# Last feed forward as eight row units in a pipeline, and entmax's powers moved from GpSimd to ScalarE, in a fused eight-block network

## What was changed

In the last feed forward the work is cut in eight units of 128 rows (u = sequence and half). x, turned to rows, and the weighted biases are accumulated in banks 6 and 7 ahead of the experts, ScalarE copies the sums out as each unit's first term, and each unit is then 8 multiply-adds on VectorE into that term; the outer gate is folded into the expert weights. Unit u uses banks 2(u mod 3) and the next, VectorE alternates between the second half of unit u and the first half of unit u+1, and each finished unit is stored by itself. The exponential of the router's softmax is released ahead of the top-two selection.

In the L1 feed forward both powers become Ln and Exp on ScalarE, the 16 short scans become two over the whole tile (a zero in the multiplier restarts each group), and several VectorE instructions are fused. The keys and values of the L2 attention are projected by TensorE and copied by ScalarE while entmax runs, and so is the product with Win1. GpSimd has no part in this stage any more. The rest of the diff, left out here, shifts the counts that later waits look for and the set-up of constants.

```diff
         if k == 2:
             e.wait_ge(s["ln_out"], LN_L2X + b + 1)
-        pe_project(e, s, m, k, b, *(m.W(7, "W" + n) for n in (wq, wk, wv)), src_q, src_kv)
+            e.matmul(m.bank[2 * b][:, 0:N], m.W(7, "W" + wq), src_q, start=True, stop=True,
+                     skip_group_check=True).then_inc(s["p_made"], 1)
+        else:
+            pe_project(e, s, m, k, b, *(m.W(7, "W" + n) for n in (wq, wk, wv)), src_q, src_kv)
...
+        if k == 2:
+            e.wait_ge(s["p_made"], 12 + b + 1)
+            e.activation(m.t_kT[b][:, 0:N], m.bank[2 * b][:, 0:N], ACT.Identity, bias=m.W(7, "bq")).then_inc(s["p_kept_act"], 1)
+        else:
+            act_project(e, s, m, k, b, m.W(7, "b" + names[0]), m.W(7, "b" + names[1]))
...
+UNITS3F = B * NT
+
+
+def gates3(m, half):
+    return m.t_w[0][0:E3, half * BANK:(half + 1) * BANK]
+
+
+def pe_experts(e, s, m, u):
+    b, t = divmod(u, NT)
+    for j in range(2):
+        if u >= 3 and j == 0:
+            e.wait_ge(s["m3_read"], u - 2)
+        if u >= 3 and j == 1:
+            e.wait_ge(s["m3_out"], u - 2)
+        e.matmul(m.bank[2 * (u % 3) + j][:, :], m.xn[b][:, t * P:(t + 1) * P], m.W(9, "expert_w")[:, j * BANK:(j + 1) * BANK],
+                 start=True, stop=True, skip_group_check=True).then_inc(s["m3_made"], 1)
...
         made.then_inc(s["m1_logits"], 1)
+    for b in range(B):
+        b1 = m.bank[2 * b + 1]
+        e.matmul(b1[:, 0:N], m.W(7, "Wk"), m.ctx[b], start=True, stop=True, skip_group_check=True)
+        for t in range(NT):
+            made = e.matmul(b1[:, N + t * P:N + (t + 1) * P], m.ctx[b][:, t * P:(t + 1) * P], m.W(7, "Wv"), start=True,
+                            stop=True, skip_group_check=True)
+        made.then_inc(s["p_made"], 1)
+    for b in range(B):
+        e.wait_ge(s["p_kept_act"], 8 + b + 1)
+        e.matmul(m.bank[2 * b + 1][0:R1, 0:N], m.W(7, "Win1"), m.xn[b], start=True, stop=True, skip_group_check=True)
...
-        b0, b1 = m.bank[2 * b], m.bank[2 * b + 1]
+        b0 = m.bank[2 * b]
         aT = m.t_w[b][0:E1, 0:N]
         e.wait_ge(s["m1_a_kept"], b + 1)
         e.matmul(b0[0:R1, 0:N], m.W(7, "C1")[0:E1, :], aT, start=True, stop=True, skip_group_check=True)
-        e.matmul(b0[0:R1, N:2 * N], m.W(7, "C2")[0:E1, :], aT, start=True, stop=True, skip_group_check=True)
-        e.matmul(b1[0:R1, 0:N], m.W(7, "Win1"), m.xn[b], start=True, stop=True, skip_group_check=True).then_inc(s["m1_made"], 1)
+        e.matmul(b0[0:R1, N:2 * N], m.W(7, "C2")[0:E1, :], aT, start=True, stop=True,
+                 skip_group_check=True).then_inc(s["m1_made"], 1)
...
-            made = e.matmul(m.bank[2 * b][:, t * E3:(t + 1) * E3], m.xn[b][:, t * P:(t + 1) * P], m.W(9, "gate_w"),
+            u = b * NT + t
+            made = e.matmul(m.bank[7][:, u * E3:(u + 1) * E3], m.xn[b][:, t * P:(t + 1) * P], m.W(9, "gate_w"),
                             start=True, stop=True, skip_group_check=True)
         made.then_inc(s["m3_logits"], 1)
+    for u in range(2):
+        pe_experts(e, s, m, u)
+    for half in range(2):
+        if half:
+            e.wait_ge(s["m3_lowered"], 1)
+        for i in range(4):
+            b, t = divmod(4 * half + i, NT)
+            e.matmul(m.bank[6 + half][:, i * P:(i + 1) * P], m.x[b][:, t * P:(t + 1) * P], m.ident, start=(i == 0), stop=False,
+                     skip_group_check=True)
     e.wait_ge(s["m3_gate"], 1)
-    for b in range(B):
-        for t in range(NT):
-            i = b * NT + t
-            made = e.transpose(m.bank[2 * b][0:E3, t * P:(t + 1) * P], m.router[0][:, i * E3:(i + 1) * E3], m.ident)
+    for half in range(2):
+        for i in range(4):
+            u = 4 * half + i
+            made = e.transpose(m.bank[4 + half][0:E3, i * P:(i + 1) * P], m.router[0][:, u * E3:(u + 1) * E3], m.ident)
         made.then_inc(s["m3_turned"], 1)
-    for t in range(NT):
-        for j in range(2):
-            for b in range(B):
-                if t == 0:
-                    e.wait_ge(s["m3_gt"], b + 1)
-                else:
-                    e.wait_ge(s["m3_out"], b + 1)
-                e.matmul(m.bank[2 * b + j][:, :], m.xn[b][:, t * P:(t + 1) * P], m.W(9, "expert_w")[:, j * BANK:(j + 1) * BANK],
-                         start=True, stop=True, skip_group_check=True).then_inc(s["m3_made"], 1)
-        for b in range(B):
-            gT = m.t_w[b][0:E3, BANK:BANK + N]
-            e.wait_ge(s["m3_read"], 4 * t + b + 1)
-            e.matmul(m.bank[2 * b][:, 0:P], gT[:, t * P:(t + 1) * P], m.W(9, "expert_b")[0:E3, :], start=True, stop=True,
-                     skip_group_check=True)
-            e.transpose(m.bank[2 * b + 1][:, 0:P], m.x[b][:, t * P:(t + 1) * P], m.ident).then_inc(s["m3_last"], 1)
+    for half in range(2):
+        e.wait_ge(s["m3_gt"], half + 1)
+        for i in range(4):
+            made = e.matmul(m.bank[6 + half][:, i * P:(i + 1) * P], gates3(m, half)[:, i * P:(i + 1) * P],
+                            m.W(9, "expert_b")[0:E3, :], start=False, stop=True, skip_group_check=True)
+        made.then_inc(s["m3_based"], 1)
+    for u in range(2, UNITS3F):
+        pe_experts(e, s, m, u)
...
+    factor, delta, root = m.router_stat[2], m.router[6], m.router[7]
+    e.wait_ge(s["m1_var"], 1)
+    e.activation(factor, m.router_stat[1], ACT.Ln, bias=m.eps, scale=1.0 / E1).then_inc(s["m1_factor"], 1)
+    e.wait_ge(s["m1_factor"], 1)
+    e.activation(factor, factor, ACT.Exp, bias=m.log_half, scale=-0.5).then_inc(s["m1_factor"], 1)
+    for b in range(B):
+        e.wait_ge(s["p_made"], 8 + b + 1)
+        e.activation(m.t_kT[b][:, N:2 * N], m.bank[2 * b + 1][:, 0:N], ACT.Identity, bias=m.W(7, "bk"))
+        e.activation(m.t_kT[b][:, 2 * N:3 * N], m.bank[2 * b + 1][:, N:2 * N], ACT.Copy).then_inc(s["p_kept_act"], 1)
+    e.wait_ge(s["m1_delta"], 1)
+    e.activation(root, delta, ACT.Ln, bias=m.floor).then_inc(s["m1_root"], 1)
+    e.wait_ge(s["m1_root"], 1)
+    e.activation(root, root, ACT.Exp, scale=0.5).then_inc(s["m1_root"], 1)
...
     e.wait_ge(s["m3_lowered"], 1)
-    e.activation(m.router[0][:, 0:B * NT * E3], m.router[0][:, 0:B * NT * E3], ACT.Exp).then_inc(s["m3_exped"], 1)
-    for b in range(B):
-        e.wait_ge(s["m3_turned"], b + 1)
-        e.activation(m.t_w[b][0:E3, BANK:BANK + N], m.bank[2 * b][0:E3, 0:N], ACT.Copy).then_inc(s["m3_gt"], 1)
+    e.activation(m.router[0][:, 0:B * NT * E3], m.router[2][:, 0:B * NT * E3], ACT.Exp).then_inc(s["m3_exped"], 1)
+    for half in range(2):
+        e.wait_ge(s["m3_turned"], half + 1)
+        e.activation(gates3(m, half), m.bank[4 + half][0:E3, :], ACT.Copy).then_inc(s["m3_gt"], 1)
+    for b in range(B):
+        e.wait_ge(s["m3_based"], b // 2 + 1)
+        e.activation(m.t_w[b][:, 2 * BANK:2 * BANK + N], m.bank[6 + b // 2][:, b % 2 * N:(b % 2 + 1) * N],
+                     ACT.Copy).then_inc(s["m3_gt"], 1)
...
-    e.tensor_scalar(stat, stat, 1.0 / E1, None, ALU.mult).then_inc(s["dve_link"], 1)
+    e.memset(split(ones, n)[:, :, 0:1], 0.0)
+    e.wait_ge(s["dve_link"], link.next())
+    e.scalar_tensor_tensor(out=split(z, n), in0=stretch(stat, E1), scalar=-1.0 / E1, in1=split(z, n), op0=ALU.mult,
+                           op1=ALU.add).then_inc(s["dve_link"], 1)
+    e.wait_ge(s["dve_link"], link.next())
+    e.tensor_tensor(square, z, z, ALU.mult).then_inc(s["dve_link"], 1)
+    e.wait_ge(s["dve_link"], link.next())
+    e.tensor_reduce(stat, split(square, n), AX.X, ALU.add).then_inc(s["m1_var"], 1)
+    e.wait_ge(s["m1_factor"], 2)
...
     e.tensor_tensor(square, ordered, ordered, ALU.mult).then_inc(s["dve_link"], 1)
-    e.wait_ge(s["dve_link"], link.next())
-    for t in range(n):
-        cols = slice(t * E1, (t + 1) * E1)
-        e.tensor_tensor_scan(mean[:, cols], ones[:, cols], ordered[:, cols], 0.0, ALU.mult, ALU.add)
-        done = e.tensor_tensor_scan(meansq[:, cols], ones[:, cols], square[:, cols], 0.0, ALU.mult, ALU.add)
-    done.then_inc(s["dve_link"], 1)
-    e.wait_ge(s["dve_link"], link.next())
-    e.tensor_tensor(split(mean, n), split(mean, n), repeat(m.invk, n), ALU.mult)
-    e.tensor_tensor(split(meansq, n), split(meansq, n), repeat(m.invk, n), ALU.mult).then_inc(s["dve_link"], 1)
-    e.wait_ge(s["dve_link"], link.next())
-    e.tensor_tensor(tau, mean, mean, ALU.mult).then_inc(s["dve_link"], 1)
-    e.wait_ge(s["dve_link"], link.next())
-    e.tensor_tensor(tau, meansq, tau, ALU.subtract).then_inc(s["dve_link"], 1)
-    e.wait_ge(s["dve_link"], link.next())
-    e.tensor_tensor(split(tau, n), split(tau, n), repeat(m.k, n), ALU.mult).then_inc(s["dve_link"], 1)
-    e.wait_ge(s["dve_link"], link.next())
-    e.tensor_scalar(tau, tau, -1.0, 1.0, ALU.mult, ALU.add).then_inc(s["dve_link"], 1)
-    e.wait_ge(s["dve_link"], link.next())
-    e.tensor_tensor(split(tau, n), split(tau, n), repeat(m.invk, n), ALU.mult).then_inc(s["dve_link"], 1)
+    e.tensor_tensor_scan(sums, ones, ordered, 0.0, ALU.mult, ALU.add).then_inc(s["dve_link"], 1)
+    e.wait_ge(s["dve_link"], link.next())
```

(186 more changed lines are left out.)

4 lines of the change are left out of this document (removed).

## What the kernel has to compute

```python
def entmax15(z):
    z = z / 2.0
    z = z - jnp.max(z, axis=-1, keepdims=True)
    zs = -jnp.sort(-z, axis=-1)
    k = jnp.arange(1, z.shape[-1] + 1, dtype=z.dtype)
    mean = jnp.cumsum(zs, axis=-1) / k
    meansq = jnp.cumsum(zs * zs, axis=-1) / k
    ss = k * (meansq - jnp.square(mean))
    delta = (1.0 - ss) / k
    tau = mean - jnp.sqrt(jnp.clip(delta, 0.0))
    support = jnp.sum((tau <= zs).astype(jnp.int32), axis=-1, keepdims=True)
    tau_star = jnp.take_along_axis(tau, support - 1, axis=-1)
    return jnp.square(jnp.clip(z - tau_star, 0.0))

def L1_ffn(x, proj, C1, Win1, Wout1, C2, Win2, Wout2):   # 16 experts, rank 64, 512 hidden
    a = entmax15(layernorm_noaffine(jnp.einsum('btd,de->bte', x, proj)))
    g1 = jnp.einsum('bte,er->btr', a, C1)
    h = jax.nn.gelu(cp_mumoe(x, g1, Win1, Wout1), approximate=False)
    g2 = jnp.einsum('bte,er->btr', a, C2)
    return cp_mumoe(h, g2, Win2, Wout2)

def L2_xattn(q, k, v, ...):            # q is layernorm(x), k and v are both the context
    Q, K, V = q @ Wq + bq, k @ Wk + bk, v @ Wv + bv
    attn = softmax(Q @ K.T / sqrt(128))
    return layernorm(attn @ V + v) * gamma + beta

def L3_ffn(x, gate_w, gate_b, expert_w, expert_b):       # 8 experts, 2 kept
    logits = jnp.einsum('bsd,ed->bse', x, gate_w) + gate_b
    topv, topi = jax.lax.top_k(logits, 2)
    keep = jax.nn.one_hot(topi, 8, dtype=jnp.float32).sum(axis=-2)
    gate_score = jax.nn.softmax(jnp.where(keep > 0, logits, -jnp.inf), axis=-1)
    expert_out = jnp.einsum('bsd,edo->bseo', x, expert_w) + expert_b
    return jnp.einsum('bseo,bse->bso', expert_out, gate_score)
```

## Where the time went without the edit

| | |
|---|---|
| time, median of 3 runs | 1472.91 us (1463.99 to 1476.33) |
| the profiled execution's own time | 1466.33 us |
| span of its profile | 1464.2 us |
| mean granted TensorE clock | 0.934 of full |
| TensorE matmul busy | 1286.6 us (88%) |
| VectorE busy | 1019.4 us (70%) |
| ScalarE busy | 922.2 us (63%) |
| GpSimd busy | 765.6 us (52%) |
| DMA engines, mean rate | 53 GB/s |

### Profiler output for the unedited kernel

How to read it: one execution, slowest core, us unless ns; L and a number is a source line. 1 busy time by engine, 2 the same in 40 slices (tenths; PEclk the granted TensorE clock), 3 DMA queues, 4 the chain that set the end, 5 groups by cost and what they waited for, 6 DMA issues and landing times. The chain is left out here.

```text
span 1464.2 us, 45036 instructions
## 1 busy us (share of the span) xinstructions
PE 1286.6 (88%) x18000; PEld 921.9 (63%) x18000; DVE 1019.4 (70%) x2551; ACT 922.2 (63%) x2255; POOL 765.6 (52%) x757
## 2 busy tenths in 40 slices
PE   6999978999999999999999999997770988997765
PEld 5777636667776776776677767766560567884332
DVE  3666568878888888888888888884453154985545
ACT  5767656777777777777777777775550263347740
POOL 3443358887788787888878788873006000003000
PEclk9999999999999999999999999999985598996686
DMA  4000042222243224223422432230200000000000
GB/s 186 1 1 1 1 131 67 66 61 57 62 121 78 62 61 138 61 61 81 115 64 59 116 81 63 57 98 10 94 1 0 0 26 1 1 1 1 1 1 15
DMA packets 68319, 76.95 MB, mean 53 GB/s; under 512 B 14864, under 2 KB 62992, under 8 KB 67600
## 3 DMA queue, kind: packets, MB, share of 16 engines
q1 hardware_dynamic: 68112, 74.07, 19.0%
HBM read 26.31 MB, written 0.52 MB: 18 GB/s over the span
## 5 line engine op out<-in xcount | busy, mean ns | idle before, releaser
L1047 POOL TENSOR_TENSOR arena<-arena,small 128x512 f32<-128x512 f32 x96 | 100.1, 1043 | 149.5 <-DVE small L930 149.5
L906 DVE TENSOR_TENSOR arena<-banks,rotary 128x512 f32<-128x512 f32 x192 | 131.7, 686 | 30.2 <-ACT arena L765 18.3
L795 ACT ACTIVATE arena<-banks 128x512 f32<-128x512 f32 x96 | 57.4, 597 | 141.3 <-PE banks L653 141.1
L1022 POOL TENSOR_TENSOR arena<-arena 128x512 f32<-128x512 f32 x96 | 122.6, 1277 | 35.4 <-DVE arena L908 35.2
L702 PE MATMUL banks<-arena 64*64 64x32 f32 x6144 | 112.7, 221 | 15.8 <-issue 7.6
L1027 POOL TENSOR_TENSOR arena<-arena 128x512 f32<-128x512 f32 x96 | 122.5, 1276 | 0.4 <-DVE arena L908 0.4
L702 PEld LDWEIGHTS banks<-arena 64*64 64x64 f32 x6144 | 100.7, 135 | 27.6 <-ACT arena L817 12.7
L503 POOL TENSOR_TENSOR arena<-arena,small 128x512 f32<-128x512 f32 x64 | 66.5, 1039 | 90.2 <-DVE small L437 90.2
L616 PE MATMUL banks<-slot,z 128*128 128x512 f32 x192 | 100.4, 605 | 7.2 <-DVE arena L908 3.6
L717 PE MATMUL banks<-arena,slot 128*128 128x128 f32 x768 | 104.2, 279 | 2.2 <-ACT arena L825 1.9
L1034 POOL TENSOR_TENSOR arena<-arena,small 128x512 f32<-128x512 f32 x96 | 100.4, 1046 | 1.1 <-ACT small L805 1.1
(11 more groups left out here) (309 smaller groups left out, 3426.8 us busy)
## 6 DMA issues: line engine op xcount, KB each, us to landing
arena<-arena SPq DMA_DIRECT2D x576, 64.0 KB
slot<-in_pack_dram SPq DMA_DIRECT2D x28, 339.5 KB
arena<-arena SPq DMA_DIRECT2D x288, 32.0 KB
slot<-in_pack_dram SPq DMA_DIRECT2D x2, 2713.5 KB
slot<-in_pack_dram SPq DMA_DIRECT2D x1, 3333.0 KB
slot<-in_pack_dram SPq DMA_DIRECT2D x1, 2316.5 KB
slot<-in_pack_dram SPq DMA_DIRECT2D x4, 337.0 KB
slot<-in_pack_dram SPq DMA_DIRECT2D x7, 158.0 KB
```

The costliest lines, as they stand in the source:

```text
L906: e.tensor_tensor(rot, made, cos, ALU.mult)
L1022: e.tensor_tensor(m.rot_q[u % ROTS], m.rot_q[u % ROTS], m.sin_q[u % 2], ALU.add).then_inc(s["q_added"], 1)
L1047: e.tensor_tensor(p, p, stretch(m.local_small[u % 4][:, 16:24], SPAN), ALU.subtract).then_inc(s["lowered"], 1)
```

## Timing with the edit

Run time went down by 3.4%.

The kernel after the change takes 1421.14 us (median of 4 runs, 1419.42 to 1426.66) where the kernel before takes 1474.62 us in the same comparison (1463.99 to 1476.67): a ratio of 0.966, 95% interval 0.960 to 0.971. It is faster by 3.4%: some 50 us by the ratio, 53.5 us between the medians. The span of the profiled execution went from 1464.2 to 1417.6 us, the mean granted clock from 0.934 to 0.951. The experiments further down are compared with seven later runs of the kernel before (median 1472.62 us), and the ratios leave out slow runs at a lower granted clock: one of these seven (1488.36 us) and one of the four of E3 (1417.5 us).

What follows compares the result with a forecast made beforehand. Engines were taken to alternate instead of overlapping in two tail stages, with TensorE the bound behind entmax. Savings of 26 + 3 + 8 + 3 + 19 = 59 us from 1472.9 gave 1414 us, likeliest 1411, range 1396 to 1426.

Steps and rivals of the forecast that it cites:

- Entmax: L1 feed forward: Ln and Exp on ScalarE replace four GpSimd roots of 21.6 us; the stage saves 26 us.
- the first power, the scans and the fused steps: Within entmax: the first power, 16 short scans and fused steps give some 5 us beyond the roots.
- Last feed forward: From the router's logits to the end: 64 pipelined multiply-adds replace 80 VectorE instructions and their waits, taken at 19 us.
- Win1 and the early keys and values: Win1 products leave the stretch behind entmax, about 3 us net; early keys and values save the L2 attention another 3.
- TensorE's clock: Behind entmax: with TensorE idle only a few us, full clock returns earlier, up to 12 us, taken at 8.
- The base: Whole kernel: the profiled execution was 6 us faster than the 1472.9 us median, so 1411 us rather than 1414.

Runs made afterwards that it cites:

- E3: The kernel after, with products C1, C2 and Wout1 contracted over all 128 rows, added weight rows zeros: 1399.29 us against 1472.62 us, ratio 0.951.

## Afterwards

### Why the prediction was right on the whole and wrong on the clock

The main cause of the result is that entmax no longer waits on GpSimd's powers, and that VectorE and TensorE no longer take turns in the last feed forward. These two stages gained 24.4 and 19.6 us, 44.0 of the 51.3 us gained in all the stages touched; 4.9 us came behind entmax and 2.4 us in the next attention. The kernel was forecast at 1411 us, 1396 to 1426, and took 1421.14.

- **Entmax, forecast 26 us, measured 24.4.** The four roots on GpSimd, 5.43 us each, were the wait; as Ln and Exp on ScalarE they take 0.41 + 0.32 us. With the powers alone moved to ScalarE, and nothing else of the change, the stage went from 36.7 to 14.6 us. I had put 5 us on the first power, the scans and the fused steps. The powers alone made 22.1 us, so only 2.3 us are left for scans and fused steps. The 16 short scans had overlapped (one began every 0.09 us), and the two long ones that replace them take 0.42 us each.
- **Last feed forward, forecast 19 us, measured 19.6.** With that stage's part of the change put alone into the kernel before, the stage took 30.0 us instead of 50.6, so it owes nothing to the rest. VectorE's waits of 12.8 us for the experts and 6.1 us for biases and x are gone, with 4.2 us of waiting ahead of the first multiply-add left, and the 64 multiply-adds ran from 1396.65 to about 1415.6, the 19 us of the forecast. They started about 1 us later than forecast: the eight pieces of the early expert products took 5.24 us at a mean clock of 0.71, and TensorE reached the turning of x and then of the gates only afterwards. That the size came out within 1 us is partly luck, as the same unchanged stage differed by 1.9 us between two traces.
- **Win1 and the early keys and values, forecast 3 + 3 us.** Behind entmax 4.9 us went, which is about the Win1 products that were moved (4.2 us in the chain before, at half clock), and three C1 products behind them took 0.85 us instead of 1.04 each; 2.4 us went in the attention.
- **The step that failed: TensorE's clock, forecast 8 us, measured about nothing.** I read the half clock behind entmax as the price of 36 us of idle time, and expected it to end sooner with a shorter pause. The mean clock of that stretch was 0.58 before and 0.59 after the change, and the Wout1 products, which contract over 64 rows, took the same 13.95 us. The pause had not gone: TensorE still stood idle for 6.5 us, in which the clock fell from 1.00 to 0.50. With the powers alone moved, the pause was 22 us shorter than before the change and the stretch just as long (38.1 us, 38.4 before). With the pause filled with products of 128 rows the clock was 1.00 at the start, fell back to 0.50 in the midst of uninterrupted work on products over 16 and then 64 rows, and the stretch took 27.0 us instead of 33.5. With these products contracted over 128 rows instead of 16 and 64, the added rows of the weights being zeros, the clock rose to 1.00 within 4 us after the same pause, Wout1 took 7.10 us and the stretch 21.8 us instead of 33.5. So what holds the clock down in this stretch is mainly how few rows of the array its products use (11.7 us), and the pause decides at which clock they start (6.5 us when it is filled entirely). The Trainium skill, "TensorE: Matmul & The Clock Gate", "What's actually happening", says that "the default state is throttled, and activity releases the throttle". The traces agree where the products span all 128 rows, with 1.00 reached within 4 us of work; in the stretch over 16 and 64 rows TensorE was busy without a break and the granted clock stayed at 0.50.
- **The base.** I took 3 us more off because the profiled execution of the kernel before was 6 us faster than its median. 1472.9 us, the median of that time, less the 51.3 us that the stages show is 1421.6 us, so the median was the better base here; but the runs of the kernel before spread over 12.7 us (1463.99 to 1476.67), and 3 us cannot be told from that. By this account the 10 us of error are the 8 us of the clock and these 3 us, the smaller misses nearly cancelling.

### What to carry to other kernels

When one small elementwise step sits alone in the chain for 20 us, its engine is the cost: a power of 128x32 elements took 5.43 us on GpSimd, and Ln with Exp on four times as many took under 0.8 us on ScalarE. Before a shorter TensorE pause is priced as clock won back, look at how many rows the products behind it contract over. Where these were 16 and 64, as here, filling them up to 128 with zero rows (the weights were zero-padded already, and an idle engine cleared the operand) was worth 11.7 us of a 33.5 us stretch, and filling the pause 6.5 us.

### What the hardware showed that was not expected

- A busy TensorE can lose the clock: with work in every microsecond, the granted clock fell from 1.00 to 0.50 about 1.7 us into products over 64 rows with 128 columns of weights (3.6 us of products over 16 rows stood ahead of them), and rose again 3 us into products over 128 rows with 64 columns of weights. The two have the same number of weights. With the 16 and the 64 rows filled up to 128 by zero weights, and the columns as they were, the clock rose to 1.00 during the first of these products and stayed there.
- This is shown for products over few rows that run one after the other. In the first layers, at a clock of 1.00, the products over 64 rows use the two halves of the rows in turn and overlap: eight pieces of 256 columns take 1.13 us, where eight of the 32 pieces that took 7.10 us over 128 rows take 1.8. The columns of the lines, both of the kernel before, are start us, length us, what.

```profile
102.70 1.13 PE L318 MATMUL banks<-arena 64*128 64x256 f32 x8
1335.47 2.10 PE L1373 MATMUL banks<-arena 32*128 32x256 f32 x16
```

- The L3 attention took 79.7 to 93.7 us in six traces with the same instructions, at granted clocks of 0.91 down to 0.67. Its score products contract over 32 rows, but they overlap as well (the second line above: 16 pieces in 2.10 us at a clock of 0.50, where 16 Wout1 pieces at that clock take 7.0), and TensorE pauses between them (67.72 us busy of 92.00 in the kernel before). No run here changed either, so the cause of this difference, the largest from run to run, stays open.
